# Second-expert passes on half tiles found at run time, and five-operation merging of the row statistics

**Trace summary.** The page is one execution under the profiler, slowest core; times in us unless marked ns, Lnnn a source line. Parts: engine busy times, 40 slices in busy tenths (PEclk is TensorE's granted clock), DMA queues, the critical chain, the costliest instruction groups (busy, mean ns, idle before and its releaser), DMA issues.

```text
span 745.6 us, 24807 instructions
## 1 busy us (share of the span) xinstructions
PE 714.7 (96%) x6295; PEld 693.4 (93%) x6311; DVE 629.0 (84%) x3778; ACT 443.9 (60%) x1508; POOL 450.2 (60%) x555
## 2 busy tenths in 40 slices
PE   6999999998699999999999999999999999999995
PEld 4999999998389999999999999999999999999995
DVE  6899999998888888888888888888788888877773
ACT  6899999996144444444444444444444444445994
POOL 4367777677655555555555555555566667664886
PEclk8999999999799999999999999999999999999998
DMA  4455555541332413133153533534752415462563
GB/s 153 123 152 153 154 155 155 154 127 56 97 112 74 132 37 104 37 100 100 37 156 117 155 102 103 146 101 115 231 147 81 117 53 168 126 206 65 97 116 46
DMA packets 46356, 86.89 MB, mean 117 GB/s; under 512 B 11024, under 2 KB 14864, under 8 KB 46272
## 3 DMA queue, kind: packets, MB, share of 16 engines
q1 hardware_dynamic: 29232, 55.47, 26.9%
q0 software_dynamic: 17040, 30.47, 15.2%
HBM read 183.76 MB, written 19.33 MB: 272 GB/s over the span
## 4 chain that ended last, share of the span: by engine, by line
PE 73%; DVE 19%; issue 2%; ACT 2%; POOL 2%; DMA 2%; POOLq 0%; DVEq 0%; ACTq 0%
PE bank L1343 19%; PE bank L1320 19%; PE bank L1352 15%; PE bank L1328 15%; DVE xstat L769 3%; DVE ystat L784 3%; DVE rows_s L833 2%; PE bank L1306 2%; DVE rows_s L864 2%; POOL routed_rows L558 2%; DVE mv L777 1%; DVE top L856 1%; DVE mv L791 1%; DVE coef L813 1%; ACT root L634 1%
## 5 line engine op out<-in xcount | busy, mean ns | idle before, releaser
L723 ACT ACTIVATE h_a<-bank,w1a 128x128 f32<-128x128 f32 x512 | 146.5, 369 | 243.2 <-PE bank L1320 243.2
L591 POOL DMA_INDIRECT out_rows<-y_s,xin x128 | 125.8, 983 | 157.2 <-DVE y_s L1144 146.4
L1152 DVE TENSOR_SCALAR h_b<-bank,w1b 128x128 f32<-128x128 f32 x512 | 144.2, 345 | 26.1 <-PE bank L1328 26.1
L558 POOL DMA_INDIRECT routed_rows<-rows_s,place_i x128 | 123.6, 965 | 61.6 <-DVE place_i L897 31.7
L574 POOL DMA_INDIRECT xin<-routed_rows,place_in x128 | 125.3, 979 | 44.0 <-issue 44.0
L1320 PE MATMUL bank<-xT,w1a 128*128 128x128 f32 x1024 | 135.5, 275 | 2.2 <-issue 1.8
L1343 PE MATMUL bank<-w2a,h_a 128*128 128x128 f32 x1024 | 135.4, 275 | 0.2 <-ACT h_a L723 0.2
L1352 PE MATMUL bank<-w2b,h_b 128*128 128x128 f32 x1024 | 135.3, 275 | 0.0
L1328 PE MATMUL bank<-xT,w1b 128*128 128x128 f32 x1024 | 135.3, 275 | 0.0
L1320 PEld LDWEIGHTS bank<-xT,w1a 128*128 128x128 f32 x1024 | 124.6, 192 | 2.7 <-issue 2.1
L1343 PEld LDWEIGHTS bank<-w2a,h_a 128*128 128x128 f32 x1024 | 124.6, 192 | 0.4 <-ACT h_a L723 0.4
(11 more groups left out here) (159 smaller groups left out, 1282.8 us busy)
## 6 DMA issues: line engine op xcount, KB each, us to landing
w2a<-in_w SPq DMA_DIRECT2D x128, 320.0 KB
w2b<-in_w SPq DMA_DIRECT2D x128, 320.0 KB
w1a<-in_w SPq DMA_DIRECT2D x128, 258.0 KB
w1b<-in_w SPq DMA_DIRECT2D x128, 258.0 KB
x_in<-in_x SPq DMA_DIRECT2D x32, 256.0 KB
adj_in<-in_adj SPq DMA_DIRECT2D x32, 256.0 KB
w2x<-in_w SPq DMA_DIRECT2D x7, 320.0 KB, 4.2
routed_rows<-rows_s,place_i POOLq DMA_INDIRECT x128
```

The source lines that it names most:

```text
L558: pool.indirect_dma_start(out=routed, out_offset=bass.IndirectOffsetOnAxis(ap=place_i[:, r, b:b + 1], axis=0), in_=rows_s[:, r, b, :].bitc ...
L591: pool.indirect_dma_start(out=out, out_offset=bass.IndirectOffsetOnAxis(ap=xin[:, r, META_ID:META_ID + 1].bitcast(I32), axis=0), in_=y_s[: ...
L723: last = nc.scalar.activation(h_a[:, p, k * P:(k + 1) * P], ps_ha[p][:, k * P:(k + 1) * P], ACT.Relu, bias=b1[:, H + k:H + k + 1])
L1152: last = nc.vector.tensor_scalar(h_b[:, p, k * P:(k + 1) * P], ps_hb[p][:, k * P:(k + 1) * P], w1b_s[p][:, H + k:H + k + 1], 0.0, ALU.add, ...
```

**Starting point.**

| | before |
|---|---|
| median of 3 runs | 747.46 us (745.62 to 749.0) |
| profiled execution, own time | 747.74 us |
| span of its profile | 745.6 us |
| TensorE busy | 714.7 us (96%) |
| VectorE busy | 629.0 us (84%) |
| ScalarE busy | 443.9 us (60%) |
| GpSimd busy | 450.2 us (60%) |
| chain that ended last | PE 73%, DVE 19% |

**Task.**

```python
x = x + gnn(_layernorm(x), adj, ...)          # 128 graphs x 128 nodes x 128 features
x = x + ffn(_layernorm(x), Wg, bg, W1, b1, W2, b2)

def gnn(x, adj, ...):
    h = layer_norm(x, gamma, beta)
    agg = einsum('bij,bjh->bih', adj, h)
    return x + relu(agg @ W_rel + b_rel + h @ W_root)

def ffn(x, ...):                              # 8 experts, hidden size 512
    scores, idx = top_k(x @ Wg.T + bg, 2)     # two experts of each row
    p = softmax(scores)
    combine = sum(p[..., None] * one_hot(idx, 8), axis=-2)
    for e in range(8):
        h = relu(x @ W1[e].T + b1[e])
        out = out + combine[..., e:e+1] * (h @ W2[e].T + b2[e])
    return out
```

**Modification.** The order of the pairs is another: the first expert changes at only 6 of the 27 borders, the second at 21. For the 6 there is still one extra pass on a whole tile each. For the 21, and the first bucket, each border is taken as one half tile of 64 rows; half tiles of the same second expert are put two to a pass, in 14 passes. That gives 20 extra passes for 27. Which half tile lies in which pass, and which expert the pass uses, is found at run time, by small VectorE operations and two groups of TensorE products in the steps from 40 to 28 before the last main tile. Each pass now loads its own expert's weights, into ten buffers for two; the first ten loads are issued during the last 40 main steps. The pass of index 6 waits until the adds of the six whole passes have landed.

In the graph stage the eight aggregations of row statistics of a group become three operations on the partial means and variances of all four graphs and both statistics at once, one square and one add; and the routing codes are computed behind the variances of the same step, no longer behind the reciprocal of the next.

```diff
-    PAIR = [(0, 1), (3, 1), (4, 1), (5, 1), (2, 1), (6, 1), (7, 1), (7, 5), ...]
+    PAIR = [(0, 1), (0, 2), (0, 3), (0, 4), (0, 5), (0, 6), (0, 7), (1, 7), ...]
-    STEPS = TILES + PAIRS - 1
+    WHOLE = len(CHANGES[0])                        # 6
+    HALVES = (ENDS + len(set(SECONDS))) // 2       # 14
+    PASSES = WHOLE + HALVES
+    STEPS = TILES + PASSES
+    W_RING = 10
 ...
+        COUNT_AT, SLOT_AT, SPREAD_AT, PLACE_AT = TILES - 40, TILES - 39, TILES - 34, TILES - 33
+        def gathered(t, c):
+            i = (step_of(t, c) or 0) - (TILES - 26)
+            return i if 0 <= i < PASSES else None
+        def weights_of(t, c):
+            n = step_of(t, c) or 0
+            if n < TILES:
+                i = (n - (TILES - 40)) // 3
+                return i if n >= TILES - 40 and (n - (TILES - 40)) % 3 == 0 and i < W_RING else None
+            i = n - TILES + W_RING
+            return i if i < PASSES else None
 ...
+            def load_extra(i):
+                p, done = i % W_RING, TILES + i - W_RING + 1
+                if i < WHOLE: ...
+                else:
+                    sp.wait_ge(expert_x_ready, 1)
+                    _, values = nc.values_load_multi_w_load_instructions(expert_xi[0:1, i - WHOLE:i - WHOLE + 1], ...)
+                    ...
+                if i >= W_RING:
+                    sp.wait_ge(ha_ready, done)
+                sp.dma_start(w1x[p][:, :], w1_e).then_inc(w1x_loaded[p], 16)
+                if i >= W_RING:
+                    sp.wait_ge(ya_done, done)
+                    sp.wait_ge(skip_ready, done)
+                sp.dma_start(w2x[p][:, :], w2_e).then_inc(w2x_loaded[p], 16)
 ...
             def add_y(c):
-                for i in range(c - TILES):
-                    a, b = sorted((n, EXTRA[i]))
-                    if b < LAST[a]:
+                if c == TILES + WHOLE:
+                    for i in range(WHOLE):
                         pool.wait_ge(stored[i % RING], 16 * uses(0, TILES + i, RING))
 ...
-            def x_aggr(t, c):
-                for b in range(GB):
-                    last = nc.vector.bn_aggr(mv[:, 0, b, :], xstat[:, b, :])
-            def y_aggr(t, c):
-                for b in range(GB):
-                    last = nc.vector.bn_aggr(mv[:, 1, b, :], ystat[:, b, :])
+            def merge(t, c, x_too, y_too):
+                nc.vector.tensor_tensor(between[:, at, :], stat[:, at, :, 1], stat[:, at, :, 4], ALU.subtract)
+                nc.vector.tensor_tensor(means[:, at, :], stat[:, at, :, 1], stat[:, at, :, 4], ALU.add)
+                nc.vector.tensor_tensor(within[:, at, :], stat[:, at, :, 2], stat[:, at, :, 5], ALU.add).then_inc(between_ready, 1)
+            def square(t, c, x_too, y_too):
+                dve.wait_ge(between_ready, num(t, c) + 3)
+                nc.vector.scalar_tensor_tensor(out=squares[:, at, :], in0=between[:, at, :], scalar=P / 4.0, in1=between[:, at, :],
+                                               op0=ALU.mult, op1=ALU.mult).then_inc(squares_ready, 1)
+            def add_squares(t, c, x_too, y_too):
+                dve.wait_ge(squares_ready, num(t, c) + 3)
+                nc.vector.tensor_tensor(total[:, at, :], within[:, at, :], squares[:, at, :], ALU.add).then_inc(total_ready, 1)
 ...
             def step(t, c):                         # VectorE, graph stage
                 recip(...)
-                now(codes, 3)
                 shifts(...)
-                now(buckets, 3)
                 now(x_stats, -2)
 ...
                 now(x1, 1)
-                now(x_aggr, -2)
+                now(top, 2)
                 now(y_stats, 1)
-                now(top, 2)
-                now(y_aggr, 1)
                 now(find, 2)
+                merge(...)
+                square(...)
                 meta_norm(t, c)
+                add_squares(...)
+                now(powers_of_two, 2)
                 vars_(...)
-                now(meta_gate, 2)
+                now(codes, 2)
+                now(meta_gap, 2)
+                now(buckets, 2)
```

More of the change, by code:

```diff
@@ L38, in build_gnn_moe @@
     assert all((p[0] == q[0]) != (p[1] == q[1]) for p, q in zip(PAIR, PAIR[1:]))
[L40 to L50, removed]
+    CHANGES = [[n for n in range(1, PAIRS) if PAIR[n][k] != PAIR[n - 1][k]] for k in range(2)]
+    ENDS = len(CHANGES[1])
+    SECONDS = [PAIR[0][1]] + [PAIR[n][1] for n in CHANGES[1]]
+    WHOLE = len(CHANGES[0])
+    HALVES = (ENDS + len(set(SECONDS))) // 2
+    PASSES = WHOLE + HALVES
+    HALF = P // 2
     CAP = T
@@ L113, in build_gnn_moe @@
         adj_in = sb("adj_in", [P, 4, GB, P])
-        xstat = sb("xstat", [P, GB, 6])
-        ystat = sb("ystat", [P, GB, 6])
-        mv = sb("mv", [P, 2, GB, 2])
+        stat = sb("stat", [P, 2, GB, 6])
+        means = sb("means", [P, 2, GB])
+        between = sb("between", [P, 2, GB])
+        within = sb("within", [P, 2, GB])
+        squares = sb("squares", [P, 2, GB])
+        total = sb("total", [P, 2, GB])
         var = sb("var", [P, 3, GB])
@@ new lines, in build_gnn_moe @@
+        half_at = sb("half_at", [P, ENDS + 2])
+        half_pick = sb("half_pick", [P, 2, 3, ENDS])
+        half_run = sb("half_run", [P, 2, 3])
+        half_i = sb("half_i", [P, 2], I32)
+        half_tile = sb("half_tile", [P, 2])
+        half_upper = sb("half_upper", [P, 1])
+        half_base = sb("half_base", [P, 1])
+        half_diff = sb("half_diff", [P, 3])
+        half_own = sb("half_own", [P, 3])
+        half_past = sb("half_past", [P, 2, PAIRS])
+        half_main = sb("half_main", [P, 2])
@@ new lines, in build_gnn_moe @@
+        half_has = sb("half_has", [P, 3])
+        half_x = sb("half_x", [P, 1])
+        half_val = sb("half_val", [P, 4])
+        half_hot = sb("half_hot", [P, E], BF16)
+        counted_s = sb("counted_s", [P, 2, E])
+        counts = sb("counts", [P, E])
+        counts_i = sb("counts_i", [P, 2, E], I32)
+        evens = [sb(f"evens{i}", [P, 8 + E]) for i in range(2)]
+        behind = sb("behind", [P, E])
+        slot_e = sb("slot_e", [P, E])
+        slot_of = sb("slot_of", [P, 1])
+        in_slot = sb("in_slot", [P, 2, HALVES])
@@ new lines, in build_gnn_moe @@
+        slot_val = sb("slot_val", [P, 4, 2, HALVES], BF16)
+        pass_val = sb("pass_val", [P, 4, HALVES])
+        off_i = sb("off_i", [P, 1], I32)
+        off_f = sb("off_f", [P, 1])
+        half_row = sb("half_row", [P, 2, HALVES])
+        half_out = sb("half_out", [P, 2, HALVES])
+        passed_x = sb("passed_x", [P, HALVES, PAIRS])
+        shift_x = sb("shift_x", [P, HALVES])
+        place_x = sb("place_x", [P, PASSES], I32)
+        outside = sb("outside", [P, PASSES])
+        expert_x = sb("expert_x", [P, PASSES])
@@ L168, in build_gnn_moe @@
         y_x = sb("y_x", [P, RING, P])
-        w1x = [sb(f"w1x{i}", [P, H + HC]) for i in range(2)]
-        w2x = [sb(f"w2x{i}", [P, H + P]) for i in range(2)]
+        w1x = [sb(f"w1x{i}", [P, H + HC]) for i in range(W_RING)]
+        w2x = [sb(f"w2x{i}", [P, H + P]) for i in range(W_RING)]
         xin = sb("xin", [P, RING, ROW])
-        xx = sb("xx", [P, PAIRS - 1, ROW])
+        xx = sb("xx", [P, PASSES, ROW])
         w1a = [sb(f"w1a{i}", [P, H + HC]) for i in range(2)]
@@ L256, in build_gnn_moe @@
         outside_ready = sem("outside_ready")
-        w1x_loaded = [sem(f"w1x_loaded{i}") for i in range(2)]
-        w2x_loaded = [sem(f"w2x_loaded{i}") for i in range(2)]
+        w1x_loaded = [sem(f"w1x_loaded{i}") for i in range(W_RING)]
+        w2x_loaded = [sem(f"w2x_loaded{i}") for i in range(W_RING)]
+        halves_ready = sem("halves_ready")
+        counted = sem("counted")
+        slots_ready = sem("slots_ready")
+        passes_spread = sem("passes_spread")
+        expert_x_ready = sem("expert_x_ready")
         xx_loaded = [sem(f"xx_loaded{i}") for i in range(RING)]
@@ L335, in build_gnn_moe, with step_of @@
         AHEAD = 40
[L337 to L340, removed]
+        COUNT_AT, SLOT_AT, SPREAD_AT, PLACE_AT = TILES - 40, TILES - 39, TILES - 34, TILES - 33
+        def step_of(t, c):
+            return ROUND * t + c if isinstance(t, int) else None
+        def gathered(t, c):
[8 more added lines that the diff above has]
+            return i if i < PASSES else None
         def run_b(eng, step):
@@ L467, in step_b @@
                     load_w1b(t, c + 2, b, new_b)
[L468 to L473, removed]
+                if weights_of(t, c) is not None:
+                    load_extra(weights_of(t, c))
             for i in range(-2, 0):
@@ L547, in _ @@
             lay(nc.gpsimd.tensor_copy(spare_f[:, :], spare_i[:, :]))
-            lay(nc.gpsimd.tensor_copy(first_row[:, :], first_row_i[:, :]))
+            lay(nc.gpsimd.tensor_copy(first_row[:, :, :], first_row_i[:, :, :]))
+            lay(nc.gpsimd.tensor_copy(expert_f[:, :], expert_i[:, :]))
+            lay(nc.gpsimd.tensor_copy(slot_f[:, :, :], slot_i[:, :, :]))
+            for k in range(2):
```

(133 more changed lines are left out.)

191 lines of the change are left out of this document (110 added, 81 removed).

**Forecast.** TensorE was taken to bound the extra passes, and VectorE, stopped near 5.2 us a group by ScalarE and TensorE, the graph stage. The sum was 747.5 - 12 - 6 + 1 = 730.5 us, between 723 and 738.

**After the run.** New time over old: 0.9908, so faster.

| | before | after |
|---|---|---|
| median | 747.5 us (745.62 to 749.0, 4 runs) | 739.96 us (739.24 to 741.19, 4 runs) |
| ratio, 95% interval | | 0.9908 [0.9889, 0.9926] |
| span of the profile | 745.6 us | 738.2 us |
| first product of the first extra pass | 681.8 us | 681.49 us |
| end of TensorE's last product | 737.4 us | 723.4 us |

The kernel is 7.5 us faster, where 17 us were forecast. The table splits the 7.4 us between the two spans: 0.3 us ahead of the passes, 13.7 us on TensorE in them (55.6 against 41.9 us), and 6.6 us given back behind TensorE's end.

The account below looks back on a forecast made before the run.

Parts of the forecast that it names:

- the seven passes fewer: Extra passes at the end, bound by TensorE: 1.97 us each, so seven fewer take away 13.8 us.
- the graph stage, where 6 us were forecast: Graph stage: VectorE's work per group shrinks, saving 0.2 us in each of about 29 groups, 6 us.
- the price of the small operations on VectorE: Graph stage: eight aggregations take 0.73 us a group, the five operations in their place about 0.45 us.
- The assumptions behind the term: Graph stage: VectorE could go down by 0.3 to 0.4 us a group, but ScalarE and TensorE stop it near 5.2.
- The second term: GpSimd's seventh add waits for the sixth to land: set back 2.7 us, regaining 0.12 us a pass, 1.5 us given back.
- The strongest way to a slower kernel: Tail: ten passes' weight loads last 76 us where 39 are planned, kernel ends about 767 us; held unlikely in full.
- The set-up between the stages and the work in the main steps: VectorE: small operations in about ten main steps cost about 1 us; set-up between the stages gets no longer.
- the passes with the wait: Tail: 13.8 us from seven passes fewer, 1.5 us given back to the wait, a gain of 12 us.

**Why the prediction was right and wrong.**

The main cause of the measured gain is the seven passes fewer. The prediction took 1.97 us a pass and 13.8 us in all; TensorE's stretch of passes fell from 55.6 to 41.9 us, 13.7 us. That term was right. With the graph stage put back to its old form the kernel still took 740.08 us, so the rest of the change brings nothing that can be seen.

The forecast of 730.5 us missed 739.96 us, and its range, in two of its terms and in one that it did not have.

The largest miss is the graph stage, where 6 us were forecast and none came. The step that failed is the price of the small operations on VectorE: the eight aggregations of row statistics were taken as 0.73 us a group and the five operations in their place as 0.45 us. 0.73 us is the sum of two durations, 0.37 and 0.36 us, but VectorE starts the next operation before one ends: by the distances between starts the aggregations cost 0.56 us. The five operations are 0.15 to 0.24 us long. The first three start 0.07 to 0.08 us apart and cost about 0.23 us together. The square and the add behind it each need a result just made; with these two left out VectorE's stretch fell from 1.84 to 1.40 us, so they and their holds cost 0.44 us. That is 0.67 us for the five, more than the eight that they replace. Moving the routing codes into the wait for the square root won back about 0.1 us, an estimate from the same distances (1.28 us without the aggregations before, 1.84 - 0.67 = 1.17 us without the five after). From the merging to the next statistics VectorE spends 1.84 us a group in both kernels, and the groups come every 5.36 us before and 5.39 us after. (The prediction's 5.41 us a group is 92 us divided by 17 whole groups; the starts stand 5.36 us apart.)

The assumptions behind the term were sound. VectorE does set the pace, and something else stops it near 5.2 us: with the square and the add left out, VectorE had 0.44 us less to do in a group, the pace fell by 0.22 us to 5.17 us, and the kernel took 734.76 us, about 5 us less. The saving simply was not there.

The Trainium skill, "VectorE: DVE Perf Modes", section "The DRAIN you can't avoid", says that the next operation does not start until the pipe is empty, and that a next operation that is not held starts earlier. This trace agrees with the second half: operations of 0.16 us that wait for nothing start 0.07 to 0.08 us apart, those that wait for a result just made 0.12 to 0.20 us behind the one ahead.

The second term is the new wait on GpSimd, which issues each pass's accumulating DMA (an add) to the output: the seventh add waits until the sixth has landed. The prediction had the mechanism, set the wait at 2.7 us and left 1.5 us of it at the end. The step that failed is the size of that wait: it left out what the weight loads of the passes do to a landing. The wait was 5.56 us. The ten weight loads of the last passes keep the DMA engines full from 690 to 705 us (share 1.01 to 1.11), exactly when the sixth add is on its way. With those loads left out the wait was 2.76 us, the forecast size, and the time 737.41 us; with the wait taken away and the loads kept, 736.52 us; with both away, 736.74 us. So it takes the two together: full DMA engines and an engine that waits for a landing on them.

What it cost is read from how far the last add starts behind TensorE's end. That is 1.7 us in the kernel before, 6.9 us with the whole change, 2.9 us without the late loads and 2.3 us without the wait. So 5.1 us were given back where 1.5 us were forecast: 4.0 us go with the loads, 0.6 us more with the wait itself, on DMA engines without the loads, and 0.6 us stay even without it. The forecast's own arithmetic held where its condition did: without the late loads 1.2 us were given back. So little comes back because GpSimd has an add every 1.85 us and TensorE a pass every 1.97 us: 0.12 us a pass, with 13 passes to go.

The Trainium skill, "DMA: Bandwidth & Descriptors", section "Latency and other measured facts", gives the latency of device memory as 0.2 us on average and 2 us at high load. The direction agrees with this trace, 2.76 us of wait without the loads and 4.4 to 5.6 us with them; no run here separates memory latency from the queueing of the transfers.

A further 1.5 us was in no term. From the start of the last add to the end of the span the kernel before takes 6.5 us, and every kernel with the new passes 8.0 us, whether the late loads, the wait or the statistics are left out. The last traffic of the profile ends about 2.9 us behind the start of the last add in both, so the time is spent in quiet. Twenty-two unused semaphores in the kernel before left it at 6.4 us. Its cause stays open; no run took back the new loads from run-time addresses or the longer program one by one.

The strongest way to a slower kernel, that TensorE would starve for the weights of its passes, did not come true. Ten buffers were enough: TensorE is busy 5.00 of 5.00 us in each stretch from 690 to 710 us. The loads did their harm through another engine's wait instead. The set-up between the stages and the work in the main steps, for which 1 us was put down, can't be told from nothing: the graph stage's last scatter starts 0.6 us sooner and the first pass's first product 0.3 us sooner than before, and that product moves by up to 2.8 us between two kernels with the same work ahead of it.

The sum as measured is 13.7 - 5.1 - 1.5 + 0.3 = 7.4 us, the difference of the two spans. Against the forecast of 12 + 6 - 1 = 17 us, the passes with the wait brought 8.6 us for 12, all that lies ahead of them 0.3 us for 5, and the end took 1.5 us for nothing.

**What to carry to other kernels.**

Price small operations by the distance from start to start in the timeline, never by their durations. Five operations, two of which need a result just made, cost about 0.67 us here, and the eight that they replaced 0.56 us. When work is taken from the engine that sets the end, look at the next one in line: GpSimd needed only 0.12 us a step less than TensorE, so of the 5.2 us by which the wait put back the seventh add, 4.6 us were left at the end. And before a wait for a DMA to land is added, look at what else will be on the DMA engines at that moment. The kernel before also let some adds wait for earlier ones to land, but only for adds four or more passes back (about 8 us at 1.97 us a pass), and no stop between its adds was over 1.04 us.

**What the runs showed of the hardware.**

Ten loads of 578 KB (two transfers each) within 20 us filled the DMA engines (share 1.01 to 1.11, up to 366 GB/s). TensorE was not slowed (41.9 us of passes with and without them), and adds that waited for nothing went on every 1.85 to 1.92 us. Landings came later: the wait for the sixth add's by 1.6 to 2.8 us, that for the last main tile's rows, ahead of the first add, by 1.1 us. Two operations of 8 elements a partition, with the holds for their operands, cost VectorE 0.44 us a group; three of the same size that wait for nothing about 0.23 us.
